# Convolution taps read from two PSUM banks, diagonal blocks copied by ScalarE, and a new order of all engines in a gated delta-rule block

## The chip, the core and the metric

The kernel runs on one core of a Trainium2 chip. The metric is the device time of one execution in microseconds. Before the change the median of three runs is 3131.8 us (3127.43 to 3132.26).

## The reference

The input is x, 2048 tokens of width 256 in float32. A layer-normed copy goes through a linear-attention block with 16 key heads and 32 value heads of 128 (two value heads share a key head), and the result is added to x; a mixture of 8 experts (two per token) follows. The attention block is what the change touches:

```python
mixed = lax.conv_general_dilated(mixed, conv_w, window_strides=(1,), padding=[(KCONV - 1, 0)], ...)
mixed = jax.nn.silu(mixed).transpose(0, 2, 1)      # q, k, v; KCONV = 4, one filter per channel
q = _l2norm(q); k = _l2norm(k)
def step(state, ts):
    q_t, k_t, v_t, g_t, b_t = ts
    state = state * g_t[..., None, None]
    kv_mem = jnp.einsum('bhk,bhkv->bhv', k_t, state)
    delta = b_t[..., None] * (v_t - kv_mem)
    state = state + jnp.einsum('bhk,bhv->bhkv', k_t, delta)
    o_t = jnp.einsum('bhk,bhkv->bhv', q_t, state)
    return (state, o_t)
core = core * lax.rsqrt(jnp.mean(core * core, axis=-1, keepdims=True) + EPS)
core = core * (1.0 + norm_w) * jax.nn.silu(z)
return jnp.einsum('bsv,hv->bsh', core, W_out)
```

## The kernel before, in words

Part 1 norms x, transposes it and makes the gates. Part 3 is the mixture of experts. The change is in part 2, the linear attention.

Part 2 works on pairs of a key head and a group of 512 tokens, four groups for each of 16 heads: 64 pairs. A group has four chunks of 128 tokens, and a chunk has two value heads. The recurrence over the tokens of a chunk is replaced by a 128x128 triangular system, whose inverse is made for the eight (chunk, value head) pairs of a group together.

Four pairs are in work at once, in a software pipeline that is written out by hand. In one round, every engine runs its part of four stages, for four neighbouring pairs:

- i1: project 512 tokens to q, k and two v slices of 128 channels (`pe_project`, L460; six matmuls with weights and x split in a high and a low part), convolve each slice with four taps, and apply silu (`act_tanh`, `dve_silu`).
- i2: transposes and norms of k, q and v; the products q k^T (`pe_qk`) and k k^T (`pe_kk`, L693), the decay (`pe_decay`, L714), a_t = k k^T x decay x gate (`dve_at`, L732), and the inverse in ten groups of small matmuls (`pe_inv` 1 to 10). Between the groups stand copies and 32x32 transposes on VectorE and ScalarE (`dve_inv0` to `dve_inv7`, `act_pw1`, `act_pw2`, `act_inv8` to `act_inv10`).
- i3: the scan over the four chunks: `pe_ks` (L917), `dve_resid` (L935), `pe_tr` (L943), `act_u`, `pe_ktu` (L969), `dve_state`; the output is from `pe_qs` (L926), `act_oq`, `pe_au` (L979) and `dve_o`. The z projections (`pe_z`) are also here.
- i4: transposes of the output (`pe_ot`, L1029), the gate (`dve_gate`, L1039), the output projection (`pe_out`, L1053) and its accumulation (`dve_acc`, L1060).

The order of the work is that of the calls in `pe_step`, `act_step`, `dve_step` and `pool_step`, one list for each engine, and each engine goes through its list in order. A semaphore wait at an instruction holds everything behind it on that engine. GpSimd's list holds its share of the convolution, the small norms, `pool_gm`, `pool_attn` and `pool_kdecay`.

All projections, z as well, use PSUM bank 0. The output transposes use bank 1. `act_raw` (L490) copies a projection to SBUF (`raw`, with three halo columns from the group before), and so frees the bank. GpSimd then multiplies taps 0 and 1 and adds them, and VectorE adds taps 2 and 3:

```python
pool.tensor_scalar(conv_out(it, j), raw[:, j, 0:GT], conv_w[:, j, 0:1], 1.0, ALU.mult, ALU.mult)
pool.tensor_scalar(tap1[:, :], raw[:, j, 1:1 + GT], conv_w[:, j, 1:2], 1.0, ALU.mult, ALU.mult)
pool.tensor_tensor(conv_out(it, j), conv_out(it, j), tap1[:, :], ALU.add)
dve.scalar_tensor_tensor(out=conv_out(it, j), in0=raw[:, j, k:k + GT], scalar=conv_w[:, j, k:k + 1], ...)
```

The inverse starts with the 32x32 diagonal blocks of a_t. `dve_inv0` (L768) makes four copies, one for each quarter of the partitions, of 32 partitions x 256 columns, each multiplied by the mask `m16`; `dve_blk` (L773) transposes them, and `pe_inv` 1 (L853) waits for that. Lines L853 are all the groups of 32x32 matmuls; their names tell them apart: `bank<-blk,blk_t` is group 1, `bank<-pw,pt` group 2, `bank<-blk,pt` the sixth.

Of the kernel before, what the change touches and what calls it, by code (L numbers as in the profile page):

```python
# [317 lines left out]
def part2(nc, scope, sem, sb, bank, env):  # L318
# [70 lines left out]
    names = """w_ready wz_ready whi_ready wlo_ready wzhi_ready wzlo_ready zp_ready conv_loaded proj_ready raw_ready zt_ready z_done halo_done tap1_done taps_done conv_step tanh_done  # L389
# [65 lines left out]
    def project(pe, hi, lo, cols, it):  # L455

        tokens = slice(g_of(it) * GT, (g_of(it) + 1) * GT)
        terms = [(w, x, t) for t in range(HT) for w, x in ((hi, x_hi), (lo, x_hi), (hi, x_lo))]
        for n, (w, x, t) in enumerate(terms):
            last = pe.matmul(bank[0][:, :], w[:, t, cols], x[:, t, tokens], start=(n == 0), stop=(n == len(terms) - 1))  # L460
        return last

    def pe_project(pe, it, j):
# [3 lines left out]
        if j == 0:  # L467
            wait(pe, s["raw_ready"], back(it, 1), NCT, NCT)
            wait(pe, s["z_done"], back(it, 3), RV, RV)
        else:  # L470
            wait(pe, s["raw_ready"], it, NCT, j)
        project(pe, w_hi, w_lo, slice(j * P, (j + 1) * P), it).then_inc(s["proj_ready"], 1)

    def pe_z(pe, it, r, i1):
# [4 lines left out]
        if r:  # L479
            wait(pe, s["z_done"], it, RV, r)  # L480
        elif i1:
            wait(pe, s["raw_ready"], i1, NCT, NCT)
# [8 lines left out]

    def act_ztanh(act, it, r):
        wait(act, s["zp_ready"], it, RV, r + 1)
        wait(act, s["z_done"], it, RV, r)
# [1354 lines left out]
```

## Time and profile before

| | |
|---|---|
| median of three runs | 3131.8 us (3127.43 to 3132.26) |
| the profiled execution, its own time | 3134.93 us |
| its span, first to last instruction | 3133.2 us |
| TensorE busy in the span | 2781.2 us (89%), 43962 matmuls |
| VectorE / ScalarE / GpSimd busy | 2387.5 / 1398.5 / 1918.3 us |
| mean granted TensorE clock | 0.961 |

The rows below come from this one execution. The busy time of an engine is the part of a stretch in which at least one of its instructions runs. The ends of matmuls are modelled, and matmuls overlap, so how long TensorE needs for a piece is read from the start of one row to the start of the next. The wait rows give the idle time of an engine before an instruction and what ended that idle time.

### The profile page before, as it was taken

To read this page: it belongs to the slowest core of one execution; us is meant where nothing else is said; L and a number is where in the kernel's file an instruction comes from. 1 tells how busy PE (TensorE), PEld (TensorE's weight loads), DVE (VectorE), ACT (ScalarE), POOL (GpSimd) and SP (SyncE) were. 2 spreads that over 40 slices of the span, in tenths; PEclk is the share of its full clock that TensorE was granted. 3 is DMA by queue.
4 is the path that set the end of the run, shared out by engine and by line. 5 is a ranking of instruction groups with operands and counts; after the bars stand their busy time and mean duration, and the time that the engine had idled before them with its cause. 6 is when DMAs were issued, how large, how long until landed. Compare 5 with 4: busy or idle time off the path is not lost. (4 is left out here: it accounts for less than half of the span.)

```text
span 3133.2 us, 107579 instructions
## 1 busy us (share of the span) xinstructions
PE 2781.2 (89%) x43962; PEld 2255.5 (72%) x43962; DVE 2387.5 (76%) x4885; ACT 1398.5 (45%) x4111; POOL 1918.3 (61%) x2484
## 2 busy tenths in 40 slices
PE   3689999999999999999999999999999999439993
PEld 2577777777777777777777777777777777328872
DVE  3588888998998899898999898888899886411112
ACT  2355555555555555555555555455555554101110
POOL 2667677777777777776777777677777773330003
PEclk9699999999999999999999999999999999569997
DMA  2000000000000000000000000000000000222222
GB/s 104 15 3 6 12 6 12 6 12 6 13 6 13 6 13 6 13 6 13 6 13 6 13 6 13 6 13 6 13 6 13 6 6 3 81 79 88 87 87 89
DMA packets 44107, 70.93 MB, mean 23 GB/s; under 512 B 3952, under 2 KB 32752, under 8 KB 42992
## 3 DMA queue, kind: packets, MB, share of 16 engines
q1 hardware_dynamic: 35312, 50.59, 5.0%
q0 software_dynamic: 3072, 8.39, 0.8%
q8 instruction: 343, 5.62, 0.8%
q10 hardware_dynamic: 5248, 5.24, 0.5%
q14 instruction: 132, 1.08, 0.1%
HBM read 47.44 MB, written 16.78 MB: 20 GB/s over the span
## 5 line engine op out<-in xcount | busy, mean ns | idle before, releaser
L550 DVE SCALAR_TENSOR_TENSOR v_s<-raw,conv_w,v_s 128x512 f32<-128x512 f32 x256 | 318.1, 1262 | 2.4
L490 ACT ACTIVATE raw<-bank 128x512 f32<-128x512 f32 x256 | 152.5, 596 | 371.7 <-PE bank L460 371.7
L950 ACT ACTIVATE u_sb<-bank,k_g 128x128 f32<-128x128 f32 x512 | 167.5, 367 | 279.5 <-PE bank L943 279.1
L587 POOL TENSOR_TENSOR g_m<-upto,g_hl 128x1024 fp32r<-128x1024 f32 x128 | 266.7, 2104 | 2.5 <-POOL g_hl L581 0.4
L664 POOL TENSOR_SCALAR k_d<-k_n,gate 128x128 f32<-128x128 f32 x512 | 263.0, 531 | 0.0
L1053 PE MATMUL bank<-gated,wo_sb 128*128 128x512 f32 x512 | 247.0, 605 | 0.9 <-issue 0.9
L460 PE MATMUL bank<-x_hi,w_hi 128*128 128x512 f32 x512 | 226.4, 442 | 10.7 <-DVE w_lo L440 7.2
L768 DVE TENSOR_TENSOR blk_t<-a_t,m 32x256 f32<-32x256 f32 x256 | 223.5, 873 | 4.7
L985 DVE SCALAR_TENSOR_TENSOR state<-state,gate,bank 128x128 f32<-128x128 f32 x512 | 164.6, 332 | 79.3 <-PE bank L969 79.3
L1808 POOL DMA_INDIRECT y_g<-expert_rows,get_u x32 | 30.3, 947 | 310.1 <-DMA expert_rows<-y_sb 300.6
L935 DVE SCALAR_TENSOR_TENSOR resid<-bank,gate,v_n 128x128 f32<-128x128 f32 x512 | 159.8, 342 | 72.2 <-issue 38.4
L540 POOL TENSOR_SCALAR tap<-raw,conv_w 128x512 f32<-128x512 f32 x256 | 213.7, 835 | 0.0
L629 POOL TENSOR_SCALAR k_p<-k_ss 128x4 f32<-128x4 f32 x64 | 14.0, 219 | 313.1 <-ACT junk L613 313.1
L460 PE MATMUL bank<-x_hi,w_lo 128*128 128x512 f32 x512 | 203.5, 397 | 0.0
L460 PE MATMUL bank<-x_lo,w_hi 128*128 128x512 f32 x512 | 203.3, 397 | 0.0
L917 PE MATMUL bank<-state,k_s 128*128 128x128 f32 x1024 | 193.3, 291 | 3.4 <-DVE state L909 1.9
L969 PE MATMUL bank<-u_sb,k_d 128*128 128x128 f32 x1024 | 194.1, 292 | 1.1 <-ACT u_sb L950 1.0
L542 POOL TENSOR_TENSOR v_s<-v_s,tap 128x512 f32<-128x512 f32 x128 | 185.8, 1451 | 10.7
L943 PE MATMUL bank<-resid,inv_t 128*128 128x128 f32 x1024 | 185.4, 293 | 3.3 <-issue 1.6
L969 PEld LDWEIGHTS bank<-u_sb,k_d 128*128 128x128 f32 x1024 | 154.2, 190 | 42.3 <-issue 31.7
L1756 DVE TENSOR_SCALAR h_t<-bank 128x320 f32<-128x320 f32 x64 | 31.4, 491 | 182.6 <-PE bank L1650 182.6
L960 ACT ACTIVATE o_q<-bank,q_e 128x128 f32<-128x128 f32 x512 | 160.6, 368 | 21.7 <-issue 10.9
(263 smaller groups left out, 8306.5 us busy)
## 6 DMA issues: line engine op xcount, KB each, us to landing
w_sb<-w SPq DMA_DIRECT2D x16, 1024.0 KB, 9.1
w_sb<-w_heads SPq DMA_DIRECT2D x16, 512.0 KB, 4.2
slot_rows<-oacc SPq DMA_DIRECT2D x5, 1024.0 KB, 8.0
d_sb<-slot_rows SPq DMA_DIRECT2D x8, 640.0 KB, 10.8
expert_rows<-y_sb ACTq DMA_DIRECT2D x8, 640.0 KB, 9.2
w_sb<-w_heads SPq DMA_DIRECT2D x16, 256.0 KB, 3.0
wo_sb<-w_out SPq DMA_DIRECT2D x16, 256.0 KB, 2.6
x_all<-x SPq DMA_DIRECT2D x4, 512.0 KB, 5.2
```

The source lines that it names most:

```text
L460: last = pe.matmul(bank[0][:, :], w[:, t, cols], x[:, t, tokens], start=(n == 0), stop=(n == len(terms) - 1))
L540: pool.tensor_scalar(tap1[:, :], raw[:, j, 1:1 + GT], conv_w[:, j, 1:2], 1.0, ALU.mult, ALU.mult).then_inc(s["tap1_done"], 1)
L542: pool.tensor_tensor(conv_out(it, j), conv_out(it, j), tap1[:, :], ALU.add).then_inc(s["taps_done"], 1)
L550: dve.scalar_tensor_tensor(out=conv_out(it, j), in0=raw[:, j, k:k + GT], scalar=conv_w[:, j, k:k + 1], in1=conv_out(it, j), op0=ALU.mult, ...
L587: pool.tensor_tensor(g_m[:, n, :, :], upto[:, :].unsqueeze(1).to_broadcast([P, NU, T]), g_hl[:, n, g_of(it) * NU:(g_of(it) + 1) * NU].unsq ...
L664: last = pool.tensor_scalar(k_d[:, ring(it, 2), c, r, :], k_n[:, c, :], gate2[:, 0, g_of(it) * GC + c, r:r + 1], 1.0, ALU.mult, ALU.mult)
L768: last = dve.tensor_tensor(blk_t[rows, :, :], a_t[rows, :, rows], every(m16)[rows], ALU.mult)
L917: pe.matmul(scan_cols(r, 0), keys(it, c), state[:, r, :], start=True, stop=True).then_inc(s["ks_ready"], 1)
L943: pe.matmul(scan_cols(r, 1), inv_t[:, ring(it, 2), c * RV + r, :], resid[:, r, :], start=True, stop=True).then_inc(s["tr_ready"], 1)
L950: act.activation(u_sb[:, r, :], scan_cols(r, 1), ACT.Copy, scale=k_g[:, ring(it, 2), c, r:r + 1]).then_inc(s["u_ready"], 1)
L969: pe.matmul(scan_cols(r, 2), k_d[:, ring(it, 2), c, r, :], u_sb[:, r, :], start=True, stop=True).then_inc(s["ktu_ready"], 1)
L1053: last = pe.matmul(bank[2 + m][:, :], wo_sb[:, r, m * P:(m + 1) * P], gated[:, r, :], start=(r == 0), stop=(r == RV - 1))
```

## The change: what it does

**Taps.** `raw` and `act_raw` go. Projections alternate between banks 0 and 1 (slices 0 and 2 in bank 0, slices 1 and 3 in bank 1; z 0 and 1, and the output transposes 0 and 1, use the two banks too). ScalarE writes the projection times tap 0 straight into the output tile, shifted by three columns, and the projection times tap 1 into `tap1`; VectorE adds taps 2 and 3, with the projection read from PSUM; GpSimd only adds `tap1`. The output tiles are three columns wider: what reaches beyond the group lands there and is copied by `pool_halo` to the head of the next group's tile.

**Diagonal blocks.** ScalarE copies the four quarters unmasked (`act_blk`), and VectorE multiplies all 128 partitions by the mask in one operation.

**Order.** The four lists and their waits are written anew; the SP list swaps two weight loads.

```diff
-            last = pe.matmul(bank[0][:, :], w[:, t, cols], x[:, t, tokens], start=(n == 0), stop=(n == len(terms) - 1))
+            last = pe.matmul(bank[to][:, :], w[:, t, cols], x[:, t, tokens], start=(n == 0), stop=(n == len(terms) - 1))
...
-        if j == 0:
-            wait(pe, s["raw_ready"], back(it, 1), NCT, NCT)
-            wait(pe, s["z_done"], back(it, 3), RV, RV)
+        if j < 2:
+            wait(pe, s["z_done"], back(it, 3), RV, j + 1)
+            wait(pe, s["conv_step"], back(it, 1), 2 * NCT, 2 * j + 6)
         else:
-            wait(pe, s["raw_ready"], it, NCT, j)
-        project(pe, w_hi, w_lo, slice(j * P, (j + 1) * P), it).then_inc(s["proj_ready"], 1)
+            wait(pe, s["conv_step"], it, 2 * NCT, 2 * j - 2)
+            wait(pe, s["g_ready"], back(it, 3), RV, j - 1)
+        project(pe, j % 2, w_hi, w_lo, slice(j * P, (j + 1) * P), it).then_inc(s["proj_ready"], 1)
...
+    def act_taps(act, it, j):
...
+        wait(act, s["proj_ready"], it, NCT, j + 1)
+        act.activation(conv_all_out(it, j)[:, KCONV - 1:], bank[j % 2][:, :], ACT.Copy, scale=conv_w[:, j, 0:1])
...
+        act.activation(tap1[:, j % 2, :], bank[j % 2][:, :], ACT.Copy, scale=conv_w[:, j, 1:2]).then_inc(s["scaled_ready"], 1)
...
     def dve_conv(dve, it, j, k):
 
+        to = conv_all_out(it, j)[:, KCONV - 1 - k:KCONV - 1 - k + GT]
         if k == 2:
-            wait(dve, s["taps_done"], it, NCT, j + 1)
+            wait(dve, s["scaled_ready"], it, NCT, j + 1)
+            wait(dve, s["halo_done"], it, NCT, j + 1)
...
+        dve.scalar_tensor_tensor(out=to, in0=bank[j % 2][:, :], scalar=conv_w[:, j, k:k + 1], in1=to,
+                                 op0=ALU.mult, op1=ALU.add).then_inc(s["conv_step"], 1)
+
+    def pool_add(pool, it, j):
+
+        to = conv_all_out(it, j)[:, 2:2 + GT]
+        wait(pool, s["conv_step"], it, 2 * NCT, 2 * j + 2)
+        pool.tensor_tensor(to, to, tap1[:, j % 2, :], ALU.add).then_inc(s["taps_done"], 1)
...
     def dve_inv0(dve, it):
 
-        wait(dve, s["at_ready"], it, GC, GC)
-        for rows in quarter:
-            last = dve.tensor_tensor(blk_t[rows, :, :], a_t[rows, :, rows], every(m16)[rows], ALU.mult)
-        last.then_inc(s["inv_dv"], 1)
+        wait(dve, s["blk_copied"], it, 1, 1)
+        dve.tensor_tensor(blk_t[:, :, :], blk_t[:, :, :], every(m16), ALU.mult).then_inc(s["inv_dv"], 1)
...
+    def act_blk(act, it):
+        wait(act, s["at_ready"], it, GC, GC)
+        wait(act, s["inv_dv"], back(it, 1), NDV, 9)
+        for rows in quarter:
+            last = act.activation(blk_t[rows, :, :], a_t[rows, :, rows], ACT.Copy)
+        last.then_inc(s["blk_copied"], 1)
...
-    def pe_ot(pe, it, r):
+    def pe_ot(pe, it, r, i1):
         if r == 0:
             wait(pe, s["o_ready"], it, GC, GC)
-            wait(pe, s["g_ready"], back(it, 1), RV, RV)
-        else:
-            wait(pe, s["g_ready"], it, RV, r)
+        if i1:
+            wait(pe, s["conv_step"], i1, 2 * NCT, 2 * r + 2)
+        wait(pe, s["z_done"], it, RV, r + 1)
...
     def sp_step(sp, i1, i2, i3, i4):
+        if i3:
+            sp_zweights(sp, i3)
         if i1:
             sp_weights(sp, i1)
-        if i3:
-            sp_zweights(sp, i3)
...
+        if i1:
+            pe_project(pe, i1, 2)
+        if i3:
+            pe_au(pe, i3, 1)
+        if i1:
+            pe_project(pe, i1, 3)
+        if i2:
+            pe_inv(pe, i2, 1)
```

Three places of the order follow; the names are those of the tiles, and the brackets name the semaphores that an instruction waits for. Line numbers are those of each kernel for itself.

TensorE, from k k^T (`bank<-k_s`) to the second group of the inverse (`bank<-pw,pt`), first of each run of matmuls, before:

```order
L693 MATMUL bank<-k_s 128x128 [waits vn_ready]
...
L460 MATMUL bank<-x_hi,w_hi 128x512 [waits raw_ready,wlo_ready]
...
L1053 MATMUL bank<-gated,wo_sb 128x512 [waits qkm_ready,g_ready,wo_ready]
...
L969 MATMUL bank<-u_sb,k_d 128x128 [waits u_ready]
L460 MATMUL bank<-x_hi,w_hi 128x512 [waits raw_ready,wlo_ready]
...
L917 MATMUL bank<-state,k_s 128x128 [waits s_ready]
L979 MATMUL bank<-u_sb,attn 128x128 [waits oq_ready,u_ready]
...
L853 MATMUL bank<-blk,blk_t 32x32 [waits inv_dv,inv_act]
...
L460 MATMUL bank<-x_hi,w_hi 128x512 [waits raw_ready,wlo_ready]
...
L853 MATMUL bank<-pw,pt 32x64 [waits inv_pw]
```

and now:

```order
L700 MATMUL bank<-k_s 128x128 [waits vn_ready]
...
L938 MATMUL bank<-state,q_s 128x128 [waits o_ready,s_ready]
...
L1041 MATMUL bank<-ident,o_s 128x128 [waits z_done,conv_step]
...
L981 MATMUL bank<-u_sb,k_d 128x128 [waits u_ready] x2
L459 MATMUL bank<-x_hi,w_hi 128x512 [waits g_ready,conv_step,wlo_ready]
...
L991 MATMUL bank<-u_sb,attn 128x128 [waits oq_ready,u_ready]
...
L459 MATMUL bank<-x_hi,w_hi 128x512 [waits g_ready,conv_step,wlo_ready]
...
L865 MATMUL bank<-blk,blk_t 32x32 [waits inv_dv,inv_act]
...
L929 MATMUL bank<-state,k_s 128x128 [waits s_ready] x2
L865 MATMUL bank<-pw,pt 32x64 [waits inv_pw]
```

The last projection moved from behind the first group of the inverse to ahead of it, and the first output projection from ahead of it to behind the second group.

VectorE, from the a_t products to the first transposes of the inverse, before:

```order
L708 TENSOR_TENSOR qk_m<-bank,upto 128x512 [waits attn_ready,qk_ready]
L732 SCALAR_TENSOR_TENSOR a_t<-bank,k_g,decay 128x128 [waits decay_ready,kg_ready,inv_pe,kk_ready]
...
L768 TENSOR_TENSOR blk_t<-a_t,m 32x256 [waits at_ready]
L768 TENSOR_TENSOR blk_t<-a_t,m 32x256 x3
L773 STREAM_TRANSPOSE blk<-blk_t 128x256 [waits inv_dv]
L775 SCALAR_TENSOR_TENSOR pw<-blk,id 128x8x32 [waits inv_dv]
L550 SCALAR_TENSOR_TENSOR q_s<-raw,conv_w,q_s 128x512 [waits taps_done]
L780 STREAM_TRANSPOSE pt<-bank 128x256 [waits inv_pe]
```

and now:

```order
L739 SCALAR_TENSOR_TENSOR a_t<-bank,k_g,decay 128x128 [waits decay_ready,kg_ready,inv_pe,kk_ready]
...
L1051 SCALAR_TENSOR_TENSOR gated<-bank,nw,z_s 128x512 [waits op_ready,ot_ready]
L997 SCALAR_TENSOR_TENSOR state<-state,gate,bank 128x128 [waits qs_ready,ktu_ready] x2
L774 TENSOR_TENSOR blk_t<-blk_t,m 128x256 [waits blk_copied]
L778 STREAM_TRANSPOSE blk<-blk_t 128x256 [waits inv_dv]
L780 SCALAR_TENSOR_TENSOR pw<-blk,id 128x8x32 [waits inv_dv]
L785 STREAM_TRANSPOSE pt<-bank 128x256 [waits inv_pe]
L715 TENSOR_TENSOR qk_m<-bank,upto 128x512 [waits attn_ready,qk_ready]
```

The masked q k^T product (`qk_m`) went behind the first transposes, and a gate and two state updates stand where VectorE would wait for ScalarE's copies.

GpSimd, from the q norms to the gate products of the next round, now:

```order
L657 TENSOR_TENSOR q_e<-gate,q_r 128x8 [waits gate2_ready,oq_ready,qr_ready]
L1032 TENSOR_TENSOR core_ss<-core_ss,o_ss 128x4 [waits rr_ready,oss_ready]
L557 TENSOR_TENSOR q_s<-q_s,tap 128x512 [waits conv_step]
L557 TENSOR_TENSOR k_s<-k_s,tap 128x512 [waits conv_step]
L748 TENSOR_TENSOR attn<-qk_m,decay 128x1024 [waits au_ready,decay_ready,qkm_ready]
L671 TENSOR_SCALAR k_d<-k_n,gate 128x128 [waits ktu_ready,gate2_ready,kn_ready]
...
L557 TENSOR_TENSOR v_s<-v_s,tap 128x512 [waits conv_step] x2
```

The additions of q and k stand ahead of the attention product, those of the two v slices behind the k decay.

## Rows read from the trace of the kernel before

**Rows 1.** The page, its first line.
```profile
span 3133.2 us, 107579 instructions
```
**Rows 2.** Windows, 300 to 2600 us: length, busy time of PE, PEld, DVE, ACT, POOL.
```profile
300.00:2600.00 2300.00, 2184.61 (x38483) 1781.32 (x38480) 2053.85 (x4089) 1196.76 (x3566) 1638.18 (x2086) 1.00 0.03 9
```
**Rows 3.** The page, costliest groups: an operation made once per round.
```profile
L629 POOL TENSOR_SCALAR k_p<-k_ss 128x4 f32<-128x4 f32 x64 | 14.0, 219 | 313.1 <-ACT junk L613 313.1
```
**Rows 4.** Waits of TensorE, 300 to 2600 us: total us, times, longest.
```profile
PE bank L853 <- DVE blk L773: 59.4, 58, 1.0
PE bank L853 <- issue: 22.3, 35, 1.5
PE bank L714 <- DVE oacc L1060: 13.3, 52, 0.7
PE bank L595 <- ACT decay L722: 8.0, 22, 0.4
```
**Rows 5.** Timeline of TensorE: start us, us, engine, line, operation.
```profile
1008.54 0.71 PE L917 MATMUL bank<-state,k_s 128*128 128x128 f32 x4
1009.18 0.74 PE L853 MATMUL bank<-blk,pt 32*32 32x32 f32 x62
...
1025.19 0.48 PE L460 MATMUL bank<-x_hi,w_hi 128*128 128x512 f32 x1
...
1026.67 0.60 PE L969 MATMUL bank<-u_sb,k_d 128*128 128x128 f32 x4
1027.11 0.61 PE L979 MATMUL bank<-u_sb,attn 128*128 128x128 f32 x4
1027.55 0.42 PE L917 MATMUL bank<-state,k_s 128*128 128x128 f32 x2
...
1031.36 1.06 PE L693 MATMUL bank<-k_s 128*128 128x128 f32 x8
1032.17 0.48 PE L460 MATMUL bank<-x_hi,w_hi 128*128 128x512 f32 x1
...
1038.83 0.74 PE L853 MATMUL bank<-blk,blk_t 32*32 32x32 f32 x64 [1.02 <-DVE blk L773]
1039.51 0.50 PE L460 MATMUL bank<-x_hi,w_hi 128*128 128x512 f32 x1
...
1041.08 0.98 PE L853 MATMUL bank<-pw,pt 32*32 32x64 f32 x54
```
**Rows 6.** Timelines of VectorE and ScalarE in the same round.
```profile
1032.45 2.16 DVE L732 SCALAR_TENSOR_TENSOR a_t<-bank,k_g,decay 128x128 f32<-128x128 f32 x8
1034.65 3.56 DVE L768 TENSOR_TENSOR blk_t<-a_t,m 32x256 f32<-32x256 f32 x4
1038.24 0.45 DVE L773 STREAM_TRANSPOSE blk<-blk_t 128x256 f32<-128x256 f32 x1
...
1040.17 0.43 DVE L780 STREAM_TRANSPOSE pt<-bank 128x256 f32<-128x256 f32 x1
...
1040.64 0.38 ACT L820 ACTIVATE pw<-bank 128x256 f32<-128x256 f32 x1 [2.86 <-DVE pt L780]
```
**Rows 7.** VectorE's lines L768 and L1039, 300 to 2600 us: ns min/median/max.
```profile
L768 DVE TENSOR_TENSOR blk_t<-a_t,m x232: 421/830/1418, 319.7 to 2584.6; 32x256 f32<-32x256 f32 x116
...
L1039 DVE SCALAR_TENSOR_TENSOR gated<-bank,nw,z_s x116: 736/741/751, 310.5 to 2576.3; 128x512 f32<-128x512 f32 x116
```
**Rows 8.** Timeline of GpSimd beside the masked copies.
```profile
1035.22 0.85 POOL L540 TENSOR_SCALAR tap<-raw,conv_w 128x512 f32<-128x512 f32 x1
```
**Rows 9.** Groups by line, 1000 to 2000 us: busy us, mean ns of one, idle before.
```profile
L550 DVE SCALAR_TENSOR_TENSOR v_s<-raw,conv_w,v_s 128x512 f32<-128x512 f32 x100 | 126.9, 1288 | 0.9
...
L540 POOL TENSOR_SCALAR tap<-raw,conv_w 128x512 f32<-128x512 f32 x100 | 83.8, 838 | 0.0
...
L490 ACT ACTIVATE raw<-bank 128x512 f32<-128x512 f32 x101 | 60.1, 596 | 142.7 <-PE bank L460 142.7
```
**Rows 10.** VectorE's residual, line L935, 300 to 2600 us: ns min/median/max.
```profile
L935 DVE SCALAR_TENSOR_TENSOR resid<-bank,gate,v_n x464: 322/343/353, 309.3 to 2596.5; 128x128 f32<-128x128 f32 x155
```

More of the change, by code:

```diff
@@ L477, in pe_z @@
             pe.wait_ge(s["wzlo_ready"], head(it) * RV + (r + 1))
[L479 to L482, printed above, removed]
-        else:
-            wait(pe, s["z_done"], back(it, 1), RV, RV)
-        project(pe, wz_hi, wz_lo, slice(r * P, (r + 1) * P), it).then_inc(s["zp_ready"], 1)
-    def act_raw(act, it, j):
-        wait(act, s["proj_ready"], it, NCT, j + 1)
-        wait(act, s["halo_done"], it, NCT, j + 1)
-        act.activation(raw[:, j, KCONV - 1:], bank[0][:, :], ACT.Copy).then_inc(s["raw_ready"], 1)
+        if i1:
+            wait(pe, s["conv_step"], i1, 2 * NCT, 2 * r + 6)
+        else:
+            wait(pe, s["g_ready"], back(it, 1), RV, r + 1)
+        project(pe, r, wz_hi, wz_lo, slice(r * P, (r + 1) * P), it).then_inc(s["zp_ready"], 1)
+    def act_taps(act, it, j):
+        if j == 0:
+            wait(act, s["qs_ready"], back(it, 4), GC, GC)
+            act.wait_ge(s["convw_ready"], head(it) + 1)
+        elif j == 1:
+            wait(act, s["ks_ready"], back(it, 4), NU, NU)
+        else:
+            wait(act, s["v_ready"], back(it, 2), RV, j - 1)
+        wait(act, s["proj_ready"], it, NCT, j + 1)
+        act.activation(conv_all_out(it, j)[:, KCONV - 1:], bank[j % 2][:, :], ACT.Copy, scale=conv_w[:, j, 0:1])
+        if j < 2:
+            wait(act, s["taps_done"], back(it, 1), NCT, NCT + j - 1)
+        else:
+            wait(act, s["taps_done"], it, NCT, j - 1)
+        act.activation(tap1[:, j % 2, :], bank[j % 2][:, :], ACT.Copy, scale=conv_w[:, j, 1:2]).then_inc(s["scaled_ready"], 1)
     def act_ztanh(act, it, r):
@@ L494, in act_ztanh @@
         wait(act, s["z_done"], it, RV, r)
-        act.activation(zt[:, :], bank[0][:, :], ACT.Tanh, scale=0.5).then_inc(s["zt_ready"], 1)
+        act.activation(zt[:, :], bank[r][:, :], ACT.Tanh, scale=0.5).then_inc(s["zt_ready"], 1)
     def dve_z(dve, it, r):
@@ L508, in pool_convw, with conv_all_out @@
             pool.tensor_copy(conv_w[:, :, :], conv_all[:, bass.ds(head(it), 1), :, :].rearrange("p a c k -> p (a c) k")).then_inc(s["convw_ready"], 1)
-    def pool_halo(pool, it, j):
-        wait(pool, s["conv_step"], back(it, 1), 2 * NCT, 2 * j + 2, met=s["conv_loaded"])
-        if first(it):
-            pool.memset(raw[:, j, 0:KCONV - 1], 0.0).then_inc(s["halo_done"], 1)
-        else:
-            pool.tensor_copy(raw[:, j, 0:KCONV - 1], raw[:, j, GT:]).then_inc(s["halo_done"], 1)
-    def conv_out(it, j):
+    def conv_all_out(it, j):
         if j < 2:
@@ L521, in conv_out, with pool_halo @@
         return v_s[:, ring(it, 2), j - 2, :]
-    def pool_taps(pool, it, j):
-        wait(pool, s["raw_ready"], it, NCT, j + 1)
+    def conv_out(it, j):
+        return conv_all_out(it, j)[:, 0:GT]
+    def pool_halo(pool, it, j):
         if j == 0:
-            wait(pool, s["qs_ready"], back(it, 4), GC, GC)
+            wait(pool, s["qs_ready"], back(it, 4), GC, GC, met=s["conv_loaded"])
         elif j == 1:
```

252 lines of the change are left out of this document (121 added, 131 removed).

## The prediction

> **What bounds the kernel now.** I read the stage windows first. In the stretch from 300 to 2600 us, the steady part of the linear-attention stage, TensorE is busy for 2184.6 of 2300 us at a granted clock of 1.00, VectorE for 2053.9, GpSimd for 1638.2 and ScalarE for 1196.8 [rows 2]. The stretch holds 58 rounds of the software pipeline, so a round takes 39.7 us and TensorE stands idle for 115.4 / 58 = 1.99 us of it. The whole run has 64 such rounds [rows 3]. TensorE sets the time: the change takes no matmul away, so it can win at most these idle microseconds, 64 x 1.99 = 127 us.
>
> Next I read TensorE's waits in the same stretch [rows 4]. More than half of the idle time is one wait: the first group of the 32x32 inverse (L853) for the transposed diagonal blocks of VectorE (L773), 59.4 / 58 = 1.02 us in each round. The decay product (L714) waits for VectorE's accumulation, 0.23 us per round, and the k transposes (L595) for ScalarE's decay, 0.14. Waits for the issue itself, 22.3 us in the largest row, are 0.4 to 0.5 per round, and nothing in the change touches them.
>
> Then I read one round in the timelines. The product k k^T starts at 1031.36, VectorE's eight a_t products at 1032.45, its four masked copies at 1034.65, the transpose at 1038.24, and TensorE goes on at 1038.83 [rows 5, 6]. The four copies take 3.56 us, 0.83 each in the median and from 0.42 to 1.42 [rows 7], while GpSimd runs taps beside them [rows 8]. The largest wait is therefore a chain: a_t 2.20 us, masked copies 3.59, transpose and hand-over 0.59, with the 1.09 us of the product ahead: 7.47 us against the matmuls that TensorE has to do meanwhile.
>
> **The changed parts.** *Busy time.* VectorE loses the masked copies, 3.56 us [rows 6], and gets one 128x256 product; its eight tap operations, mean 1.29 us for the four on v [rows 9], read their slice from PSUM and should cost what another operation of that kind costs, 0.74 us [rows 7]. ScalarE gets eight scaled copies of 0.60 us or somewhat more for four of 0.60 [rows 9], and four block copies. GpSimd loses eight 128x512 products of about 0.84 us each [rows 9] and keeps four additions. VectorE falls by 5 to 6 us a round, GpSimd by 6.7, ScalarE grows by 4 to 5. None of this lies on TensorE's path by itself; what counts is which wait ends last.
>
> *The wait for the diagonal blocks.* From the start of k k^T: 1.09 until a_t, 2.20 for a_t, four ScalarE copies, the product, and 0.59 for transpose and hand-over. Neither the copies of 32x256 from SBUF nor the 128x256 product with both inputs in SBUF exists before. For a copy, the nearest row is the 128x256 copy from PSUM, 0.38 [rows 6]; four of them are 1.2 us overlapped, 1.54 without overlap, and at the far end 3.56, what VectorE needed. I take 1.35. For the product the nearest row is the masked copy itself, same width and same two SBUF inputs: 0.42 at the lowest and 1.42 at the highest [rows 7]. I take 0.42, because GpSimd's next instruction, the attention product, waits for qk_m, which VectorE now makes only after this point (second piece of order), so that GpSimd should stand still. With 0.10 for two more hand-overs: 1.09 + 2.20 + 1.35 + 0.42 + 0.10 + 0.59 = 5.75.
>
> TensorE has in between, by the new order: k k^T 0.81, the q product, the second output transposes and the state update, 0.44 each like the pieces of [rows 5], a projection of 1.48, the attention product 0.44, another projection 1.48: 5.53. A wait of 0.22 is left of 1.02: **0.80 us saved** per round, between 1.02 (no wait) and a loss of 0.16 with the product at 1.42 and copies at 1.54.
>
> *A wait that comes new.* The projection which stood between the first and second group of the inverse now stands before both; between them only two state products are left. The second group needs the result of the first (0.74), a VectorE transpose (about 0.43) and ScalarE's copy (0.38) with three hand-overs, 0.04 and 0.06 in the rows and 0.05 for the first: 1.70 us [rows 5, 6]. TensorE's own work is 0.68 for the first group and 0.64 for two state products between 32x32 groups [rows 5]: 1.32. **0.38 us lost** per round, bounded by 0 and by 0.6, if ScalarE's taps for the third slice end late.
>
> *Waits that go.* Output accumulations move forward on VectorE, the first ahead of the sixth step of the inverse, so the decay product no longer waits: 0.23. A q product stands between decay and k transposes: 0.44 us covers the 0.14. **0.37 saved.**
>
> *Banks.* A projection's bank is now free only after two ScalarE copies and two VectorE taps, instead of one copy. The tightest place is the first output transpose. After projection 0 (1.48, plus 0.16 until its last result): copies 1.20, taps 2 x 0.74 with a residual of 0.34 between them [rows 7, 10], hand-overs 0.15, in all 4.8 us. TensorE has projection 1.48, four short pieces 0.44, 0.44, 0.22, projection 1.48, 0.22, 0.44: 4.7. I count 0, it can cost 0.1 or more; then all of VectorE's a_t work is late by the same amount. The z projections wait for taps that end several microseconds earlier.
>
> *Heads.* In 15 of the rounds a new head begins. There, three weight subtractions stand before VectorE's first residuals, instead of one; that delays the scan by about one 128x256 operation, an estimate of 0.45 us from the 0.42 of [rows 7]: 7 us in all. The weight DMAs change places on SP, but the two are for different rounds, so neither is passed by anything.
>
> **Sum:** 0.80 + 0.37 - 0.38 = 0.79 us, times 64 = 50.6, less 7: **44 us**. The profiled execution took 3134.9 us, with a span of 3133.2 [rows 1], 3.1 above the median of 3131.8. 3134.9 - 44 = 3091, on the median's scale **3088 us**.
>
> **A rule against it.** The operations with one PSUM input keep 736 to 751 ns whatever GpSimd does; the masked copies with two SBUF inputs spread from 421 to 1418 [rows 7]. The Trainium skill, "SBUF — State Buffer", section "Who interferes with whom", states that VectorE instructions with two SBUF inputs and GpSimd instructions reading SBUF exclude each other, the later waiting for the other's end. The spread agrees. By it the new product is cheap only if no addition of GpSimd is in flight; by my walk there is none, and if there is one it is the third rival.
>
> **The rivals.**
> *All of TensorE's waits vanish but those for issue.* For it: VectorE's load falls from 90% to about 75%, and some stalls inside busy stretches may go too. Against: the second group's chain is shorter than 1.70 us nowhere. 64 x (1.99 - 0.46) = 98 us: 3034. Chance 0.14.
> *The gain is given back at the banks.* TensorE now waits for VectorE, not ScalarE, before six projections and two transposes, and several places have under 0.1 us to spare. A lateness of 0.7 us per round, about one tap, takes all: 3132. For: the rows leave no cover at the first output transpose. Against: VectorE is less loaded and recovers each round. Chance 0.11.
> *The product meets GpSimd's additions.* Its second addition must then run over two microseconds later than I place it. It costs 1.0 us more per round, so 0.79 - 1.00 = -0.21, times 64 = -13, with the heads -20: 3152, slower. Any lateness above 0.68 us per round decides that sign. For: the masked copies met GpSimd before, their median is twice their minimum [rows 7]. Against: GpSimd has 6.7 us less to do. Chance 0.13.
> *The change does not do what it says:* excluded by the order, where copies, product and taps stand.
> My forecast gets 0.62.
>
> **How the numbers follow.** 0.2% is 6 us, about what a measurement can tell from no change: below 3125.5 is faster, above 3138 slower. Faster: 0.62 and 0.14, with small parts moved: 0.77. Same: 0.09, mostly the banks. Slower: 0.14, the third rival and heavier lateness at the banks. The likeliest case's own range is 3060 to 3115, from 0 and 0.6 us for the new wait and from 0 to 0.5 for the old. The range holds most of the all-gone case and reaches towards the given-back one: 3042 to 3130.
>
> **What would show it.** In the new profile, TensorE's busy time in a round stays at 37.7 us and its period falls to about 38.9; the first inverse group waits some 0.2 us for the transpose, the second some 0.4 for ScalarE's copy, the decay product for nothing; the product takes about 0.42 us, the taps about 0.74 with a narrow spread, VectorE is busy for less than 30 us of a round and GpSimd for about 22. It is wrong if the product's median is above 0.8, if projections or output transposes wait for taps, or if TensorE's busy time per round moves.

## The result and the profile after

The changed kernel takes **3085.5 us** in the median of four runs (3082.42 to 3085.84), the kernel before 3132.03 beside it: ratio 0.9852, interval 0.9835 to 0.9869. The forecast was 3088. The span falls from 3133.2 [rows 1] to 3084.1:

```profile
span 3084.1 us, 107835 instructions
```

The window of the steady part (length, busy time of PE, PEld, DVE, ACT, POOL), which answers to [rows 2]:

```profile
300.00:2560.00 2260.00, 2201.25 (x38475) 1782.90 (x38474) 1709.80 (x3909) 1429.94 (x4015) 1066.69 (x1614) 1.00 0.03 9
```

The masked product and one of the taps, by line (ns min/median/max, first and last start), which answer to [rows 7, 9]; the first over 300 to 2560 us, the second over 1000 to 2000:

```profile
L774 DVE TENSOR_TENSOR blk_t<-blk_t,m x58: 424/425/427, 309.4 to 2536.5; 128x256 f32<-128x256 f32 x58
```
```profile
L550 DVE SCALAR_TENSOR_TENSOR v_s<-bank,conv_w,v_s x103: 708/740/752, 1021.7 to 1999.6; 128x512 f32<-128x512 f32 x103
```

From the starts of the product the period is (2536.5 - 309.4) / 57 = 39.07 us; before it was 39.69, measured between the same instructions of [rows 7]. In 2260 us lie 57.8 rounds, so TensorE is busy for 38.06 us of a round, for 37.70 before, and idle for 1.02, for 1.99 before. **The idle time fell by 0.97, and the busy time rose by 0.36**; the period shows the difference. VectorE is at 29.6 us a round, GpSimd at 18.4, where about 22 was forecast: besides the eight products that went, instructions which stayed became shorter (from 1000 to 2000 us the k decay takes 418 ns for 532 in the mean, `g_m` 1894 for 2134). Why they did, no run tested.

TensorE's waits from 300 to 2550 us (total us, times, longest), which answer to [rows 4]:

```profile
PE bank L865 <- ACT pw L832: 18.7, 58, 0.3
PE bank L865 <- DVE blk L778: 16.5, 44, 0.4
PE bank L865 <- issue: 9.6, 10, 1.6
PE bank L955 <- DVE resid L947: 5.1, 15, 0.4
```

The first group of the inverse now waits 16.5 / 58 = 0.28 us a round in the mean, for 1.02: 44 rounds wait 0.38 each, and the 14 rounds that begin a new head some 0.1, too short for this list. The second group's wait, new, is 0.32. The waits for the accumulation and for the decay are gone. In 15 rounds, one for each new head, the first inverse product of the scan waits 0.34 for residuals.

One round in TensorE's timeline, answering to [rows 5] (start, us, engine, line, operation). It begins a new head, as its first row shows:

```profile
1004.09 0.68 PE L955 MATMUL bank<-resid,inv_t 128*128 128x128 f32 x4 [0.34 <-DVE resid L947]
...
1010.70 1.06 PE L708 MATMUL bank<-q_s,k_s 128*128 128x128 f32 x8
1011.65 1.16 PE L700 MATMUL bank<-k_s 128*128 128x128 f32 x8
1012.64 0.61 PE L938 MATMUL bank<-state,q_s 128*128 128x128 f32 x4
...
1017.92 0.74 PE L865 MATMUL bank<-blk,blk_t 32*32 32x32 f32 x64
...
1019.63 1.10 PE L865 MATMUL bank<-pw,pt 32*32 32x64 f32 x64 [0.32 <-ACT pw L832]
```

and the same round on VectorE and ScalarE, answering to [rows 6]:

```profile
1010.90 0.69 DVE L690 TENSOR_TENSOR v_n<-bank,k_f 128x512 f32<-128x512 f32 x1
1011.51 1.53 DVE L550 SCALAR_TENSOR_TENSOR k_s<-bank,conv_w,k_s 128x512 f32<-128x512 f32 x2
1012.95 2.15 DVE L739 SCALAR_TENSOR_TENSOR a_t<-bank,k_g,decay 128x128 f32<-128x128 f32 x8
...
1016.87 0.43 DVE L774 TENSOR_TENSOR blk_t<-blk_t,m 128x256 f32<-128x256 f32 x1 [0.25 <-ACT blk_t L827]
1017.33 0.45 DVE L778 STREAM_TRANSPOSE blk<-blk_t 128x256 f32<-128x256 f32 x1
...
1015.14 1.69 ACT L827 ACTIVATE blk_t<-a_t 32x256 f32<-32x256 f32 x4 [1.22 <-DVE a_t L739]
```

The round behind it is an ordinary one. From k k^T to the first group it takes the same 6.27 us, but 0.37 of them are a listed wait:

```profile
1050.27 1.16 PE L700 MATMUL bank<-k_s 128*128 128x128 f32 x8
...
1056.54 0.74 PE L865 MATMUL bank<-blk,blk_t 32*32 32x32 f32 x64 [0.37 <-DVE blk L778]
```

Now read TensorE's and VectorE's rows together. k k^T starts at 1011.65, 0.06 us after v_n ends (1010.90 + 0.69 = 1011.59): it waits for v_n, and no bracket says so, because the modelled end of the row ahead (1010.70 + 1.06 = 1011.76) lies beyond the start. A wait as short as this is inside "busy". And a_t starts 1.30 after k k^T, right behind VectorE's two k taps: VectorE's own list sets it.

### The profile page after: what moved, and what is told of

The parts are those of the page before. It is cut to its first block and busy times, and to the rows that moved or that the text cites. A ratio compares the mean times of both kernels' runs of the same rounds, so it can differ in the third digit from the quotient of the medians.

```text
span 3084.1 us, 107835 instructions
## 1 busy us (share of the span) xinstructions
PE 2799.6 (91%) x43962; PEld 2259.3 (73%) x43962; DVE 2009.6 (65%) x4693; ACT 1662.2 (54%) x4623; POOL 1293.3 (42%) x1972
## 3 DMA queue, kind: packets, MB, share of 16 engines
q14 instruction: 133, 1.09, 0.1%
## 5 line engine op out<-in xcount | busy, mean ns | idle before, releaser
L748 POOL TENSOR_TENSOR attn<-qk_m,decay 128x1024 f32<-128x1024 f32 x64 | 150.7, 2355 | 355.6 <-DVE qk_m L715 355.6
L593 POOL TENSOR_TENSOR g_m<-upto,g_hl 128x1024 fp32r<-128x1024 f32 x128 | 240.5, 1894 | 2.2
L557 POOL TENSOR_TENSOR v_s<-v_s,tap 128x512 f32<-128x512 f32 x128 | 153.4, 1198 | 123.4 <-DVE v_s L550 123.4
L671 POOL TENSOR_SCALAR k_d<-k_n,gate 128x128 f32<-128x128 f32 x512 | 201.1, 416 | 0.0
L550 DVE SCALAR_TENSOR_TENSOR v_s<-bank,conv_w,v_s 128x512 f32<-128x512 f32 x256 | 188.3, 735 | 3.2 <-ACT tap L500 0.9
L955 PE MATMUL bank<-resid,inv_t 128*128 128x128 f32 x1024 | 172.5, 291 | 7.1 <-DVE resid L947 6.4
L500 ACT ACTIVATE tap<-bank,conv_w 128x512 f32<-128x512 f32 x256 | 175.5, 686 | 0.0
L938 PE MATMUL bank<-state,q_s 128*128 128x128 f32 x1024 | 162.6, 281 | 0.2
L511 DVE SCALAR_TENSOR_TENSOR z_s<-zt,bank 128x512 f32<-128x512 f32 x128 | 88.0, 687 | 109.3 <-ACT zt L505 109.3
L991 PE MATMUL bank<-u_sb,attn 128*128 128x128 f32 x1024 | 156.1, 275 | 0.4 <-ACT o_q L972 0.4
```

Source lines behind the costliest of these rows:

```text
L500: act.activation(tap1[:, j % 2, :], bank[j % 2][:, :], ACT.Copy, scale=conv_w[:, j, 1:2]).then_inc(s["scaled_ready"], 1)
L550: dve.scalar_tensor_tensor(out=to, in0=bank[j % 2][:, :], scalar=conv_w[:, j, k:k + 1], in1=to, op0=ALU.mult, op1=ALU.add).then_inc(s["con ...
L593: pool.tensor_tensor(g_m[:, n, :, :], upto[:, :].unsqueeze(1).to_broadcast([P, NU, T]), g_hl[:, n, g_of(it) * NU:(g_of(it) + 1) * NU].unsq ...
L671: last = pool.tensor_scalar(k_d[:, ring(it, 2), c, r, :], k_n[:, c, :], gate2[:, 0, g_of(it) * GC + c, r:r + 1], 1.0, ALU.mult, ALU.mult)
L938: last = pe.matmul(bank[7][:, r * T:(r + 1) * T], q_s[:, ring(it, 4), c * T:(c + 1) * T], state[:, r, :], start=True, stop=True)
L955: pe.matmul(scan_cols(r, 1), inv_t[:, ring(it, 2), c * RV + r, :], resid[:, r, :], start=True, stop=True).then_inc(s["tr_ready"], 1)
```

## The experiments

Each was timed four or five times (x2 twelve times) beside the kernel before, and the ratio is to that kernel. "Period" is the distance of rounds between 300 and 2500 us, "busy" TensorE's busy time in a round.

**Blocks alone** (x1), in the kernel before:

```diff
-        for rows in quarter:
-            last = dve.tensor_tensor(blk_t[rows, :, :], a_t[rows, :, rows], every(m16)[rows], ALU.mult)
+        wait(dve, s["blk_copied"], it, 1, 1)
+        dve.tensor_tensor(blk_t[:, :, :], blk_t[:, :, :], every(m16), ALU.mult)
...
+        if i2:
+            act_blk(act, i2)
```

> The kernel before with the block part alone: ScalarE's four copies between its second and third projection copy, one masked product on VectorE, everything else as before. Theory 1 (the chain from k k^T to the first inverse group is what the change is worth): chain 1.09 + 2.20 + 1.50 + 0.10 + product + 0.59 against 6.45 us of TensorE's own work; with the product at 0.42 to 1.42 beside GpSimd's taps it is 5.9 to 6.9, so a wait of 0 to 0.45 instead of 1.02: 37 to 65 us less, 3067 to 3095. Theory 2 (relief of VectorE and GpSimd by the taps is what counts, and the blocks alone only move the wait to the next late step): within 0.5% of before, 3116 to 3147.

Measured: 3103.05 us, ratio 0.9912 (0.9898 to 0.9927); period 39.19, busy 37.74. TensorE's waits, 300 to 2500 us:

```profile
PE bank L858 <- DVE blk L771: 21.2, 56, 0.4
...
PE bank L858 <- ACT pw L825: 13.8, 56, 0.3
PE bank L714 <- DVE oacc L1065: 13.2, 48, 0.7
```

The largest wait falls from 1.02 to 0.38 without any other part; the wait of the second group comes with it (0.25); the accumulation's stays. The product takes 1.17 here, not 0.42. Its row, and GpSimd's beside it:

```profile
1060.76 1.17 DVE L767 TENSOR_TENSOR blk_t<-blk_t,m 128x256 f32<-128x256 f32 x1 [1.76 <-ACT blk_t L820]
...
1060.36 1.28 POOL L542 TENSOR_TENSOR k_s<-k_s,tap 128x512 f32<-128x512 f32 x1
```

It starts while GpSimd adds, and ends at 1061.93, 0.29 after GpSimd's end at 1061.64. So it goes in every round but one of this run; in that one no addition is in flight, and the product takes 0.42.

**Blocks undone** (x2): the changed kernel with the four masked copies on VectorE again.

```diff
-        dve.tensor_tensor(blk_t[:, :, :], blk_t[:, :, :], every(m16), ALU.mult)
+        for rows in quarter:
+            last = dve.tensor_tensor(blk_t[rows, :, :], a_t[rows, :, rows], every(m16)[rows], ALU.mult)
...
-            act_blk(act, i2)
```

> The changed kernel with the block part undone: VectorE makes the four masked copies again, at the place of the product, behind a gate and two state updates. Theory 1: with GpSimd standing still they take 0.42 each, some 1.6 us in all, and nothing of them runs beside the gate and the states: 1.09 + 2.20 + 1.20 + 1.60 + 0.59 = 6.7 against 5.6 us of TensorE's work, a wait of 1.1 instead of 0.28: 3085 + 64 x 0.8 = 3135, that is as slow as before. Theory 2: the relief stays, so most of the gain stays: 3085 to 3105. Either way the copies' median falls from 0.82 to about 0.42.

Measured: 3125.67, ratio 0.9984 (0.9974 to 0.9995); the wait stands at 55.4 us in 56 times, 0.99, as before, though each copy takes only 0.416 now. All other parts together are worth 0.16%, the blocks alone 0.88%, both 1.48%: 0.4%, some 14 us, neither has alone. The product, which costs 1.17 in the old surroundings and 0.42 in the new, could give at most the whole wait that x1 keeps, 0.38 x 64 = 24 us. That the 14 us come from there is argued, not shown.

**The product made to meet GpSimd** (x3): in the changed kernel qk_m stands ahead of the two state updates, so that GpSimd's attention product is in flight when the masked product starts.

```diff
+        if i2:
+            dve_qkm(dve, i2)
         if i3:
             dve_state(dve, i3, 1, 0)
...
-            dve_qkm(dve, i2)
```

> The changed kernel with VectorE's masked q k^T product ahead of the two state updates, so that GpSimd's attention product (2.36 us) starts before VectorE's product of the diagonal blocks. If two operations with two SBUF inputs on the two engines exclude each other, the product waits for the attention product or runs beside it at a part of its speed: 1.4 to 2.2 us instead of 0.42, TensorE's first inverse group waits 1.0 to 1.8 us longer, 3150 to 3200. If they do not meet, only the small delay by the moved operation is left, 0.15 us per round: 3085 to 3097.

Measured: 3243.12, ratio 1.0363 (1.0343 to 1.0384): right in kind, beyond the expected end in size. The product takes 2.22 in the median (2219 to 2301 ns in the rounds from 300 to 2500 us), and ends at 1027.16, 0.27 after the end of GpSimd's 1026.89; GpSimd keeps its 2.37:

```profile
1024.94 2.22 DVE L774 TENSOR_TENSOR blk_t<-blk_t,m 128x256 f32<-128x256 f32 x1
...
1024.52 2.37 POOL L748 TENSOR_TENSOR attn<-qk_m,decay 128x1024 f32<-128x1024 f32 x1 [2.23 <-DVE qk_m L715]
```

TensorE then waits 116.2 us in 53 rounds, 2.19 each, 1.9 more than in the changed kernel. The period grows by 2.4 to 41.46, so 0.5 are not in this wait. Some of that is the clock. The rows are windows (last columns: granted clock, DMA share, GB/s) and the output projection of two neighbouring rounds:

```profile
1032.00:1034.00 2.00, 2.00 (x56) 1.00 (x58) 1.88 (x4) 1.54 (x3) 0.00 (x0) 1.00 0.03 8
...
1072.00:1074.00 2.00, 2.00 (x49) 1.49 (x41) 0.72 (x3) 0.00 (x0) 0.08 (x1) 0.50 0.03 8
...
1031.35 1.98 PE L1065 MATMUL bank<-gated,wo_sb 128*128 128x512 f32 x4
...
1073.16 2.96 PE L1065 MATMUL bank<-gated,wo_sb 128*128 128x512 f32 x4
```

After a wait of 2.26 the clock is at its lower level (0.50, 1.2 of 2.4 GHz), and four matmuls take 2.96 us; one round earlier, after 2.17, they take 1.98 at full clock. The length of the wait doesn't part the two: behind a wait of 2.17 at 491.33 us the clock is at 0.50 as well (windows, 491.6 to 494.8 us).

**Three quarters** (x4): ScalarE copies three quarters, VectorE masks the last one from a_t while it would wait, and the product covers 96 partitions.

```diff
-        for rows in quarter:
+        for rows in quarter[0:3]:
...
-        dve.tensor_tensor(blk_t[:, :, :], blk_t[:, :, :], every(m16), ALU.mult)
+        dve.tensor_tensor(blk_t[0:3 * B32, :, :], blk_t[0:3 * B32, :, :], every(m16)[0:3 * B32], ALU.mult)
...
+        dve.tensor_tensor(blk_t[rows, :, :], a_t[rows, :, rows], every(m16)[rows], ALU.mult)
```

> The changed kernel with three of the four block copies on ScalarE and the last quarter masked by VectorE straight from a_t, in the time in which it waits for ScalarE now (0.5 us per round); the second state update goes behind the first transpose. Theory 1: the chain is shorter by one copy, 0.3 us, which is the first inverse group's wait (0.28 us): 12 to 18 us less, 3067 to 3075. If that wait is not bound by ScalarE's copies: no change.

Measured: 3066.13, ratio 0.9785 (0.977 to 0.9801). The wait for the blocks is gone from the list, the second group's stays at 18.4 us in 57 times; period 38.83. The remaining 0.28 us of the old wait was real time: 64 x 0.28 = 18 us, and 19 were measured. An ordinary round of x4, TensorE and VectorE:

```profile
1038.72 1.16 PE L700 MATMUL bank<-k_s 128*128 128x128 f32 x8
...
1044.60 0.74 PE L870 MATMUL bank<-blk,blk_t 32*32 32x32 f32 x64
...
1044.01 0.45 DVE L783 STREAM_TRANSPOSE blk<-blk_t 128x256 f32<-128x256 f32 x1
```

From k k^T to the first group 5.88 us pass now, for 6.27. The group still starts right behind the transpose (1044.01 + 0.45 = 1044.46, then 0.14), as in all versions: the chain and TensorE's own work have become about equally long.

**Taps first** (x5): the two q taps back to back ahead of the residual, which frees the bank of the first output transpose earlier.

```diff
-        if i3:
-            dve_resid(dve, i3, 1, 0)
...
             dve_conv(dve, i1, 0, 3)
+            dve_resid(dve, i3, 1, 0)
```

> The changed kernel with VectorE's two taps of the first slice one behind the other, ahead of the residuals instead of one residual between them. The first output transpose then gets its bank 0.26 us earlier. Theory (bank chain): its wait of some 0.14 us, which shows only in the distance of the starts (0.58 instead of 0.44 us), goes, 0.1 us per round or more, 3076 to 3081. Rival (VectorE's whole list up to the a_t products is what is late there, the order within it does not matter): the same time goes to a later wait, 3083 to 3089.

Measured: 3085.21, ratio 0.9841 (0.9827 to 0.9854): no change. The distance from the first v transposes to the output transposes falls from 0.58 to 0.46, but k k^T still starts 0.05 to 0.06 us after v_n's end, as in the changed kernel: it waits behind the same work of VectorE. The bank is late, but here it does not set the time.

**Outputs swapped** (x6), on x4: the second output projection between the first and second group of the inverse, to cover the new wait.

```diff
         if i3:
             pe_ks(pe, i3, 2, 1)
+        if i4:
+            pe_out(pe, i4, 1, i2)
         if i2:
             pe_inv(pe, i2, 2)
...
-        if i4:
-            pe_out(pe, i4, 1, i2)
```

> The kernel with three quarters on ScalarE, and the second output projection (1.7 us) moved between the first and the second inverse group, where TensorE waits 0.32 us for ScalarE's copy; the first stays behind the second group; between the fourth, fifth and sixth group stand state update, attention and q products instead. Theory: the wait for ScalarE's copy goes to zero and no other is opened, 0.32 x 64 = 20 us less than that kernel: 3042 to 3052. Rival: the chains between the later groups are as short of work, and the fifth or sixth group waits 0.3 us more: 3062 to 3072.

Measured: 3094.36, ratio 0.9877 (0.9861 to 0.9892), 28 us slower than x4. The new wait is gone, but its cover is missing where it stood:

```profile
PE bank L896 <- DVE left L814: 24.7, 42, 1.4
```

VectorE has a tap, two residuals and an accumulation ahead of the left block (1029.23 to 1031.00). The 24.7 us are little more than the 18.4 that went; TensorE's busy time rose too, by 0.18 a round over x4's, and where that and the rest of the 28 us lie this run does not tell.

**Heads freed** (x7), on x4: the weight subtractions behind the first residuals.

```diff
+            dve_resid(dve, i3, 0, 0)
+            dve_resid(dve, i3, 0, 1)
...
-            dve_resid(dve, i3, 0, 0)
-            dve_resid(dve, i3, 0, 1)
```

> The kernel with three quarters on ScalarE, and VectorE's second and third weight subtraction behind the first residuals, as in the kernel before. By the prediction's term for new heads, 15 rounds have a wait of 0.34 us at the first residual product: 5 us less, 3058 to 3063, which five rounds can just tell. Rival: the low weight parts come later and the second projection waits for them instead: no change, 3064 to 3068, or more.

Measured: 3057.14, ratio 0.9757 (0.9744 to 0.9771); the residuals' wait is gone from the list; period 38.62. That is 9 us below x4, where 5 were expected; the two intervals just touch.

**Outputs free** (x8): x6 with x7's residuals, and with tap, accumulation and z split moved behind the left block.

```diff
-        if i1:
-            dve_conv(dve, i1, 3, 3)
         if i3:
             dve_resid(dve, i3, 3, 0)
             dve_resid(dve, i3, 3, 1)
-            dve_zsplit(dve, i3, 0)
-        if i4:
-            dve_acc(dve, i4, 1)
         if i2:
             dve_inv6(dve, i2)
             dve_inv7(dve, i2)
...
```

> Three quarters, heads freed, output 1 between the two inverse products as in the swapped order, and VectorE's tap, accumulation and z split moved behind the copies of the inverse's sixth and seventh step. Theory: the swapped order lost because VectorE came late to the copy of the left block (0.43 us mean, up to 1.4), while its gain, the 0.32 us wait of the second inverse product, is real. With VectorE's work behind that copy both hold: the period falls by about 0.3 from 38.7, 57 to 64 rounds x 0.32 = 18 to 20 us below the 3057 of the heads-freed version, 3037 to 3047 us, and no wait on the left block over 0.1. Rival: the work that is moved back makes the end of VectorE's list late (the masked product of the next round, or the residuals), a new wait of 0.3 or more stands at another product, and the time is 3057 or above.

Measured: 3198.04, ratio 1.0195 (1.0181 to 1.0209): the theory fell. GpSimd's last addition waits for the moved tap, and the gate sums stand behind it. GpSimd's rows and TensorE's waits in one round:

```profile
1065.03 1.29 POOL L557 TENSOR_TENSOR v_s<-v_s,tap 128x512 f32<-128x512 f32 x1 [7.64 <-DVE v_s L550]
...
1067.41 4.20 POOL L593 TENSOR_TENSOR g_m<-upto,g_hl 128x1024 fp32r<-128x1024 f32 x2
...
1071.66 1.19 PE L721 MATMUL bank<-g_m,after_r 128*128 128x512 f32 x4 [0.95 <-POOL g_m L593]
...
1074.94 0.63 PE L601 MATMUL bank<-ident,k_s 128*128 128x128 f32 x4 [1.65 <-ACT decay L729]
```

Gate sums (20.3 us from 300 to 2500 us) and k transposes (22.0) are two of four new waits; the others are a q product's for the state (26.3) and an inverse product's for ScalarE's `inv_t` (27.2). Which of tap and z split is to blame for each, x8 alone does not tell.

**Accumulation alone** (x9): x8 with tap and z split back in x6's place.

```diff
+        if i1:
+            dve_conv(dve, i1, 3, 3)
         if i3:
             dve_resid(dve, i3, 3, 0)
             dve_resid(dve, i3, 3, 1)
+            dve_zsplit(dve, i3, 0)
```

> The kernel of the run before, but with the last tap and the z split back ahead of the copy of the left block, so that of VectorE's work only the accumulation (0.68 us in the swapped order's timeline) is behind it. Theory: the run before was slow because GpSimd's last addition waits for that last tap, so the gate sums come late, the matmul that reads them waits (up to 1.0 us), and the decay and all behind it with it; with the tap back these waits are gone, and the left block comes 0.6 us earlier than in the swapped order, where it was 0.43 late on average. Then 3037 to 3050 us, no wait on the gate sums, the decay or the state. Rival: the left block still comes late, since the output that stood between the sixth and seventh step no longer covers VectorE's chain there; then a wait of 0.2 to 0.5 at the product that reads it, and 3055 to 3075 us.

Measured: 3065.11, ratio 0.9803 (0.979 to 0.9816). The gate sums' wait is gone, so it came from what was moved back. But the cover that left its place is missed at two others:

```profile
PE bank L910 <- ACT inv_t L853: 13.7, 29, 0.8
PE bank L896 <- DVE left L814: 9.3, 14, 0.8
```

13.7 + 9.3 = 23.0 us against the 18.4 of the second group's wait that x7 keeps: in both orders tried, moving this output projection only moves the wait.

**v early** (x10), on x7: the second v transposes ahead of the two inverse products of chunk 1.

```diff
+        if i2:
+            pe_vtrans(pe, i2, 1)
         if i3:
             pe_tr(pe, i3, 1, 0)
             pe_tr(pe, i3, 1, 1)
         if i2:
-            pe_vtrans(pe, i2, 1)
             pe_qk(pe, i2)
```

> The heads-freed version with one move on TensorE: the second v transposes ahead of the two inverse-transpose products of chunk 1 (0.44 us), so that VectorE's second v_n is ready before k k^T. Theory: part of the 0.36 us by which TensorE's busy time per round rose is waiting that the modelled ends hide, and one such wait is k k^T for v_n (in the changed kernel k k^T starts 0.06 after v_n's end, 0.95 after q k^T, where it was 0.90 in the old order). Then the distance falls from 0.95 to 0.90 or less, k k^T starts more than 0.06 behind v_n's end, TensorE's busy time per round falls by 0.05 to 0.15, and the time by 3 to 9 us below the 3057 us of the heads-freed version. Rival: 0.95 is what the eight matmuls need in this place, and the distance, the busy time and the time stay within 0.1%.

Measured: 3051.3, ratio 0.9727 (0.9708 to 0.9746), the fastest of all, though the two intervals touch; its span is 9.2 us below x7's (3045.9 for 3055.1). k k^T, in TensorE's timeline, and v_n in VectorE's:

```profile
1026.40 0.60 PE L683 MATMUL bank<-ident,v_s 128*128 128x128 f32 x4
1027.00 0.63 PE L1046 MATMUL bank<-ident,o_s 128*128 128x128 f32 x4
...
1028.35 1.06 PE L708 MATMUL bank<-q_s,k_s 128*128 128x128 f32 x8
1029.24 1.06 PE L700 MATMUL bank<-k_s 128*128 128x128 f32 x8
1030.13 0.61 PE L943 MATMUL bank<-state,q_s 128*128 128x128 f32 x4
...
1028.33 0.68 DVE L690 TENSOR_TENSOR v_n<-bank,k_f 128x512 f32<-128x512 f32 x1
```

v_n ends 0.23 ahead of k k^T, the distance from q k^T is 0.89 for 0.95, the next piece follows after 0.89 for 0.99, and busy falls from 38.01 to 37.83. So 0.18 us of a round that the profile called busy was waiting. In every fourth round k k^T still starts right behind v_n (0.05 to 0.06), with 0.99 to the next piece.

**Projection next** (x11): the changed kernel with projection 2 directly behind k k^T.

```diff
+        if i1:
+            pe_project(pe, i1, 2)
         if i3:
             pe_qs(pe, i3, 1)
...
-        if i1:
-            pe_project(pe, i1, 2)
```

> The changed kernel with projection 2 directly behind k k^T, as in the kernel before, and the q product, the second output transposes and the state updates of chunk 1 behind that projection. Theory: k k^T takes 287 ns a matmul in the new order for 275 in the old since a matmul of 128 columns with another operand follows it and not a projection; then its mean is 275 again, and 0.8 us lie between its start and the next piece, for 0.99. Rival: its length belongs to what is ahead of it (the wait for v_n), then 287 and 0.99 stay. Of the time I expect nothing better than the changed kernel's 3085: the state updates come 1.5 us later, which may make the scan late; 3080 to 3110.

Measured: 3089.36, ratio 0.9854 (0.9834 to 0.9874). k k^T keeps 287 ns a matmul whatever follows it: its length belongs to the wait ahead of it, as the rival said. Only the distance to the next piece falls, to 0.91.

## Why the forecast came close, and which step failed

**The old wait** fell to 0.28 in the mean where 0.22 was forecast, 0.74 saved for 0.80. x2 restores it whole, x1 brings most of it alone: the cause is shown. The size came close by luck, for both sums behind the 0.22 were too small. The chain from k k^T to the first group takes 6.27 (1011.65 to 1017.92), not 5.75: a_t starts 1.30 behind k k^T, since VectorE's k taps are ahead of it, not 1.09, and from a_t's end to the product 1.77 pass, not 1.40, for four copies of 0.41 take 1.69 together. The product itself is 0.42 as taken.

TensorE's own work is at most 5.88 in an ordinary round, by x4, not 5.53: mainly k k^T is 0.99 for 0.81, and the projection ahead of the small matmuls 1.62 (1042.98 to 1044.60 in x4) for 1.48. So an ordinary round waits 0.38. Only the rounds with a new head bring the mean down, and not by a gain: there TensorE's last projection starts later, right behind a weight subtraction of VectorE (1015.68 + 0.42 = 1016.10, then 1016.15), which the sum left out.

One bound was also added up wrongly: with the product at 1.42 and copies at 1.54 the prediction's own terms give a chain of 6.94 and a loss of 0.39, not 0.16.

**The new wait** is 0.32 in the list, taken as 0.38. The chain behind it was forecast exactly: 1.71 (1017.92 to 1019.63) for 1.70; the list counts from the modelled end of the state product, the forecast from starts. x1 has this wait too, x6 and x9 show what it costs to move it.

**The waits that go** went, 0.37. Waits for issue, which I held untouched, fell as well, from 22.3 us at the inverse [rows 4] to 9.6, about 0.2 a round; no run was made on these.

**Heads** cost 0.34 in 15 rounds at the residuals, taken as 0.45; x7 took that away.

**Banks**, counted as 0 with 0.1 or more possible: the first output transpose comes 0.14 late, which the prediction named as a sign of being wrong, and x5 shows that this costs nothing in the changed kernel.

**The step that failed** is "TensorE's busy time in a round stays at 37.7 us". It rose by 0.36. The groups by line, 300 to 2500 us, of the kernel before, of the changed kernel, of x2 and of x10 (last number ahead of the bar: mean ns):

```profile
L1029 PE MATMUL bank<-ident,o_s 128*128 128x128 f32 x448 | 67.2, 273 | 0.0
L693 PE MATMUL bank<-k_s 128*128 128x128 f32 x448 | 59.2, 275 | 0.0
```
```profile
L1041 PE MATMUL bank<-ident,o_s 128*128 128x128 f32 x456 | 73.2, 283 | 0.0
...
L700 PE MATMUL bank<-k_s 128*128 128x128 f32 x456 | 66.0, 287 | 0.0
```
```profile
L1043 PE MATMUL bank<-ident,o_s 128*128 128x128 f32 x448 | 71.9, 283 | 0.0
...
L700 PE MATMUL bank<-k_s 128*128 128x128 f32 x448 | 64.9, 287 | 0.0
```
```profile
L1046 PE MATMUL bank<-ident,o_s 128*128 128x128 f32 x460 | 71.5, 278 | 0.5 <-issue 0.5
...
L700 PE MATMUL bank<-k_s 128*128 128x128 f32 x464 | 62.8, 278 | 0.0
```

x1, in the old order, has busy 37.74; x2, in the new order but with the old wait, 37.97: the rise belongs to TensorE's new order, not to the blocks. In the old order a state update of 0.22 stood between the second v transposes and q k^T; the new one took it away, and k k^T meets v_n. x10 gives 0.18 back by that alone. The rest, about 0.2, stays open. The first output transpose is a candidate: in x10 it still starts 0.60 behind the first v transposes (1026.40 to 1027.00), where the piece that followed them in the old order started after 0.44. x5 freed this bank only in an order in which k k^T waited anyway; no run has both moves.

**The first rounds** gave more than the same rate: k k^T of rounds 1 and 6 starts at 111.27 and 316.37 before, at 108.40 and 304.15 now. That is 12.2 us by the sixth round; the other 58 rounds give 37.0, together 49.2, and the span fell by 49.1. By 0.62 a round the five rounds between them would have given 3.1 and gave 9.4. Why the pipeline fills faster no run tested. So the total was met by luck in part: a rate of 0.62 for the 0.68 that 0.79 less the heads makes, and a faster start, have opposite signs. The rate itself hides two larger misses, idle time that fell by 0.97 where 0.68 was forecast, and busy time that rose by 0.36 where nothing was.

**The rivals.** That all waits but issue vanish did not come: two waits of 0.3 remain, and x10, the best version, is at 0.9727 x 3131.8 = 3046 us still 12 above that rival's 3034. The gain was not given back at the banks: the first output transpose is late, but freeing it changes nothing (x5). The product met no addition: 424 to 427 ns in 58 rounds. x1 and x3 show that the mechanism of this rival is real, with 0.75 and 1.80 us for the product where I had 1.0. By the rule of the Trainium skill ("SBUF — State Buffer", section "Who interferes with whom"), the later of two such instructions waits for the other's end; both runs agree: from the third round to the last but two, the product ends 0.28 to 0.29 us after GpSimd's instruction. As it takes 0.42 alone, a part of it doesn't come after that end.

## What to carry to other kernels

The masked product, which has two SBUF inputs, was cheap only where no GpSimd instruction was in flight (0.42 us for 1.17 and 2.22): place such an operation by GpSimd's timeline, not by its own length. What freeing GpSimd was worth by itself no run isolates; without the blocks all other parts gave 0.16% (x2). When TensorE's order is written anew, look for each matmul at the piece that used to hide its operand, and compare start distances of the same rows, since a short wait is counted as busy time. A piece of work that covers one wait uncovers another where it stood; price both places before moving it.

## What was not expected of the hardware

The masked product waited for GpSimd's whole instruction and not for a share of it: 1.17 and 2.22 us instead of 0.42, ending 0.28 to 0.29 us after GpSimd's, while GpSimd's attention product kept its length, 2.37 for 2.36 in the mean of the changed kernel. And waits of some 2.2 us on TensorE were followed in some rounds by a granted clock of 0.50, which made four output matmuls take 2.96 instead of 1.98 us; in the round before, after a wait of nearly the same length, the clock stayed at 1.00. Both happen after waits of 2.17 us. What decides between the two these runs do not tell.
